# Causal attention with a top-2 expert layer on eight cores: all matmuls on the full 128 by 128 array, own rows handled apart, two output banks, and a new order of blocks and stages

## The chip, the cores and the metric

One Trainium2 chip, all eight cores, one launch. Each core computes an eighth of the result and no core talks to another. The metric is the device time in microseconds of the slowest core. TensorE is called PE here (PEld is its weight load), VectorE DVE, ScalarE ACT, GpSimd POOL, SyncE SP.

## The reference, cut to what matters

```python
B, N, DIM, HEADS, DH, EXPERTS, TOPK = 2, 1024, 128, 16, 64, 8, 2
sa, ca, ga, sb, cb, gb = split(silu(c) @ wmod)      # per batch, 6 x 128
h = layernorm(x) * (1 + ca) + sa
q = rope(h @ Wq) * DH**-0.5                         # 16 heads
k, v = split(h @ Wkv); k = rope(k)                  # one head, shared by all 16
P = softmax(causal(q @ k.T))                        # per head, 1024 x 1024
x = x + ga' * ((P @ v) @ Wo)
h = layernorm(x) * (1 + cb) + sb
probs = softmax(h @ gate_w.T); weights, chosen = top_k(probs, 2)
x = x + gb' * sum_e comb[e] * (h @ expert_w[e].T + expert_b[e])
```

ga' and gb' are the gates with their size held to at least 0.25. All inputs and the output are float32.

## The kernel before

Four cores share a batch. The 1024 rows of a batch are 8 blocks of 128; of each block a core owns 32 rows (OWN), so that causal work is the same on all. It computes keys and values of all 1024 rows, and queries, attention and experts for its 256 own rows. Four blocks of 32 own rows make a tile of 128; there are two tiles, blocks 0 to 3 and blocks 4 to 7.

Per block j (the work is named by it everywhere, `scores/j/m`, `turn/j/kb`, `pv/j/kb`), the 32 rows times 16 heads are 512 query columns, handled as 4 quads of 128:

- **scores** (L411): for each quad, queries stationary, keys moving, (j+1)*128 key columns. float32 accuracy comes from splitting each operand into a high and a low part in the rounded type fp32r: q_high*k_high + q_high*k_low in one matmul over 128 rows (q_high twice, keys high over low: `k_both`), then q_low*k_high over only 64 rows (`q_low[0:DH]`, an array tile of 64 by 128), and for the last 128 columns q_low together with 32 mask rows, a matmul over 96 rows. A job m is as many quads as fit two banks (`score_jobs`).
- **max** (DVE, L723), **exponential** with its sum (ACT, L579), **reciprocal** (DVE, L828), and the product P * 1/sum (POOL, L1013, called `inverse`).
- **turn** (PE, L507): for each block of keys kb up to j, four 128 by 128 transposes of P into one bank. ACT rounds it to `P_high` (L655), DVE makes `P_low` (L833). Six pairs in `UNSPLIT` are only copied (`P_whole`, L653).
- **pv** (PE): values times P_high (L426) and times P_low (L428) into one bank `O`; for an UNSPLIT pair one full-float32 product with a 64-column stationary operand (L423). There is one bank O: a block's first pv waits until ACT (`o_low`, L662) and DVE (L843) have taken the former block's output.
- per tile: **wo** (L517), second layernorm (DVE, one POOL power), **norm2T**, **router**, **top**, **weights**, **combT**, **bias**, **expert**, **mix** (tile 0 on POOL, L999 to L1006; tile 1 on DVE), and the store.

36 pairs (j, kb) are turned in all, 23 score jobs are computed. Before all this each half of the batch's rows (four blocks) goes through stats, normed, transposition `xT`, the modulated `hT`, `kv` and rope; own rows are copied out of the same transposition (`hT_own`, L610). The rope sum of tile 0's queries, which is written twice over (q_rows, 1024 columns), is POOL's (L993), that of the first keys DVE's (L788). The transposition `qT` makes 8 transposes for each half of a tile's heads, 32 in all.

Each engine has its order written out by hand (`ORDERS`), executes it strictly in that order and waits on semaphores. A `warm` stage on PE is a number of matmuls of ones whose result nobody reads (L438): 56 in all. PE's order before begins and goes on so (warm, n, count):

```python
("warm", 0, 13), ("mod", 0), ("xT", 0), ("warm", 1, 4), ("mod", 1), ("q", 0, 0), ("warm", 2, 1), ("q", 0, 1),
("kv", 0), ("xT", 1), ("qT", 0, 0), ("gates",), ("kT", 0), ("warm", 3, 4), ("q", 1, 0), ("kv", 1), ("scores", 0, 0),
("qT", 0, 1), ("q", 1, 1), ("warm", 4, 4), ("scores", 0, 1), ("scores", 1, 0), ("scores", 2, 0), ("warm", 5, 12),
("qT", 1, 0), ("scores", 2, 1), ("warm", 6, 7), ("scores", 3, 0), ("turn", 0, 0), ("scores", 3, 1), ("pv", 0, 0),
("warm", 7, 1), ("warm", 8, 4), ("kT", 1), ("turn", 1, 0), ("turn", 1, 1), ("qT", 1, 1), ("scores", 4, 0), ...
("pv", 7, 5), ("pv", 7, 6), ("pv", 7, 7), ("wo", 1), ("warm", 9, 6), ("norm2T", 1), ("router", 1), ...
```

`mod/1`, which needs the weight transfer `wmod`, stands ahead of `q/0/0` in it. SP issues twelve loads one after the other (x0, rope_k0, wq0, wq1, x1, rope_k1, wmod, wo, ...), ACT three (first, mask, rope_q).

Of the kernel before, what the change touches and what calls it, by code (L numbers as in the profile page):

```python
# [74 lines left out]
ORDERS = {  # L80
    "pe": [
        ("warm", 0, 13), ("mod", 0), ("xT", 0), ("warm", 1, 4), ("mod", 1), ("q", 0, 0), ("warm", 2, 1), ("q", 0, 1),
        ("kv", 0), ("xT", 1), ("qT", 0, 0), ("gates",), ("kT", 0), ("warm", 3, 4), ("q", 1, 0), ("kv", 1), ("scores", 0, 0),
        ("qT", 0, 1), ("q", 1, 1), ("warm", 4, 4), ("scores", 0, 1), ("scores", 1, 0), ("scores", 2, 0), ("warm", 5, 12),
        ("qT", 1, 0), ("scores", 2, 1), ("warm", 6, 7), ("scores", 3, 0), ("turn", 0, 0), ("scores", 3, 1), ("pv", 0, 0),
        ("warm", 7, 1), ("warm", 8, 4), ("kT", 1), ("turn", 1, 0), ("turn", 1, 1), ("qT", 1, 1), ("scores", 4, 0),
        ("turn", 2, 0), ("scores", 4, 1), ("turn", 2, 1), ("pv", 1, 0), ("scores", 4, 2), ("pv", 1, 1), ("turn", 2, 2),
        ("turn", 3, 0), ("scores", 4, 3), ("pv", 2, 0), ("pv", 2, 1), ("turn", 3, 1), ("pv", 2, 2), ("turn", 3, 2),
        ("scores", 5, 0), ("scores", 5, 1), ("turn", 3, 3), ("pv", 3, 0), ("turn", 4, 0), ("pv", 3, 1), ("pv", 3, 2),
        ("scores", 5, 2), ("turn", 4, 1), ("pv", 3, 3), ("turn", 4, 2), ("scores", 5, 3), ("turn", 4, 3), ("scores", 6, 0),  # L90
        ("wo", 0), ("turn", 4, 4), ("scores", 6, 1), ("pv", 4, 0), ("pv", 4, 1), ("scores", 6, 2), ("turn", 5, 0),
        ("turn", 5, 1), ("pv", 4, 2), ("scores", 6, 3), ("pv", 4, 3), ("turn", 5, 2), ("pv", 4, 4), ("turn", 5, 3),
        ("scores", 7, 0), ("norm2T", 0), ("turn", 5, 4), ("pv", 5, 0), ("pv", 5, 1), ("turn", 5, 5), ("pv", 5, 2),
        ("scores", 7, 1), ("turn", 6, 0), ("router", 0), ("turn", 6, 1), ("scores", 7, 2), ("pv", 5, 3), ("turn", 6, 2),
        ("pv", 5, 4), ("pv", 5, 5), ("scores", 7, 3), ("turn", 6, 3), ("turn", 6, 4), ("expert", 0), ("pv", 6, 0),
        ("turn", 6, 5), ("pv", 6, 1), ("pv", 6, 2), ("combT", 0), ("pv", 6, 3), ("turn", 6, 6), ("bias", 0), ("pv", 6, 4),
        ("turn", 7, 0), ("pv", 6, 5), ("pv", 6, 6), ("turn", 7, 1), ("turn", 7, 2), ("turn", 7, 3), ("pv", 7, 0),
        ("turn", 7, 4), ("turn", 7, 5), ("pv", 7, 1), ("pv", 7, 2), ("turn", 7, 6), ("pv", 7, 3), ("turn", 7, 7),
        ("pv", 7, 4), ("pv", 7, 5), ("pv", 7, 6), ("pv", 7, 7), ("wo", 1), ("warm", 9, 6), ("norm2T", 1), ("router", 1),
        ("expert", 1), ("combT", 1), ("bias", 1)],  # L100
    "act": [
        ("silu",), ("xT", 0), ("rows", 1), ("values", 0), ("xT", 1), ("qT", 0, 0), ("gates",), ("kT", 0), ("q", 1, 0),
        ("kv", 1), ("values", 1), ("scores", 0, 0), ("qT", 0, 1), ("q", 1, 1), ("scores", 0, 1), ("scores", 1, 0),
        ("scores", 2, 0), ("qT", 1, 0), ("scores", 2, 1), ("turn", 0, 0), ("scores", 3, 0), ("o", 0), ("scores", 3, 1),
        ("kT", 1), ("turn", 1, 0), ("qT", 1, 1), ("turn", 1, 1), ("turn", 2, 0), ("scores", 4, 0), ("turn", 2, 1),
        ("scores", 4, 1), ("o", 1), ("turn", 2, 2), ("scores", 4, 2), ("turn", 3, 0), ("scores", 4, 3), ("turn", 3, 1),
        ("o", 2), ("turn", 3, 2), ("turn", 3, 3), ("scores", 5, 0), ("turn", 4, 0), ("scores", 5, 1), ("turn", 4, 1),
# [977 lines left out]
```

## Time and profile before

| | |
|---|---|
| time, median of 3 runs | 137.64 us (137.08 to 137.91) |
| profiled execution, span of the slowest core (core 5) | 134.5 us |
| spans of the eight cores | 129.8 to 134.5 us |
| busy in the span | PE 116.6, DVE 79.5, ACT 71.0, POOL 68.4 us |
| mean granted PE clock of core 5 | 0.903 of full |

The profiled execution is given by its span alone, from the first to the last instruction of a core; the device time of the shown runs lies 3.1 us above it, which is the part around the span. All rows are from core 5. Times in them are microseconds from the start of the span.

### The profile page before, as it was taken

To read this page: it belongs to the slowest core of one execution; us is meant where nothing else is said; L and a number is where in the kernel's file an instruction comes from. 1 tells how busy PE (TensorE), PEld (TensorE's weight loads), DVE (VectorE), ACT (ScalarE), POOL (GpSimd) and SP (SyncE) were. 2 spreads that over 40 slices of the span, in tenths; PEclk is the share of its full clock that TensorE was granted. 3 is DMA by queue.
4 is the path that set the end of the run, shared out by engine and by line. 5 is a ranking of instruction groups with operands and counts; after the bars stand their busy time and mean duration, and the time that the engine had idled before them with its cause. 6 is when DMAs were issued, how large, how long until landed. Compare 5 with 4: busy or idle time off the path is not lost.

```text
span 134.5 us, 1648 instructions; the slowest of 8 cores (129.8 to 134.5 us)
## 1 busy us (share of the span) xinstructions
PE 116.6 (87%) x532; PEld 79.7 (59%) x532; DVE 79.5 (59%) x187; ACT 71.0 (53%) x148; POOL 68.4 (51%) x56
## 2 busy tenths in 40 slices
PE   5918893598999999889999999999999999987560
PEld 4615742567667766657857578677776477356320
DVE  0074379541543328593759499797987955433383
ACT  3185305338517337974554785669769847430110
POOL 2030839199999984913352419665465599000100
PEclk9985559959995999995599999999999999999996
DMA  4889500000000000000000000000000000000000
GB/s 56 261 242 273 189 0 2 0 0 0 5 0 0 0 2 0 0 0 0 5 0 0 0 0 0 5 0 0 0 0 0 2 7 0 20 0 0 2 0 20
DMA packets 4921, 3.67 MB, mean 27 GB/s; under 512 B 392, under 2 KB 4272, under 8 KB 4912
## 3 DMA queue, kind: packets, MB, share of 16 engines
q1 hardware_dynamic: 4448, 3.15, 8.1%
q10 hardware_dynamic: 464, 0.41, 1.6%
q8 instruction: 4, 0.07, 0.2%
q14 instruction: 5, 0.04, 0.1%
HBM read 3.43 MB, written 0.13 MB: 26 GB/s over the span
## 4 chain that ended last, share of the span: by engine, by line
PE 54%; issue 12%; DVE 11%; POOL 6%; DMA 5%; ACT 4%; SPq 4%; POOLq 0%; DVEq 0%; ACTq 0%
PE X L411 20%; PE X L507 8%; PE X L438 7%; DMA wmod_sb<-wmod_dram 5%; PE X L488 4%; PE O L426 4%; PE O L428 3%; POOL P L1013 3%; ACT P L579 3%; DVE k_rows L788 2%; SPq L363 2%; POOL y_all L1003 2%; DVE max_neg L723 2%; PE O L423 1%; PE X L496 1%
## 5 line engine op out<-in xcount | busy, mean ns | idle before, releaser
L1013 POOL TENSOR_TENSOR P<-P,recips 128x1024 f32<-128x1024 f32 (+4 forms) x23 | 34.8, 1522 | 28.7 <-DVE recips L828 28.6
L723 DVE TENSOR_REDUCE max_neg<-X 128x1 f32<-128x640 f32 (+7 forms) x23 | 22.7, 986 | 15.2 <-PE X L411 14.9
L579 ACT ACTIVATE P<-X,max_neg 128x128 f32<-128x128 f32 (+7 forms) x32 | 23.6, 742 | 9.6 <-DVE max_neg L723 9.4
L655 ACT CAST P_high<-X 128x512 fp32r<-128x512 f32 x30 | 17.5, 586 | 14.4 <-PE X L507 11.3
L833 DVE TENSOR_TENSOR P_low<-X,P_high 128x512 fp32r<-128x512 f32 x30 | 20.0, 681 | 7.7 <-ACT P_high L655 7.5
L507 PE MATMUL X<-first_sb,P 128*128 128x128 f32 x144 | 22.8, 290 | 0.2 <-ACT P_whole L653 0.2
L438 PE MATMUL X<-ones_r 128*128 128x512 f32 x56 | 21.7, 539 | 1.5 <-POOL ones_r L1029 1.5
L411 PE MATMUL X<-k_high,q_low 64*128 64x512 f32 (+4 forms) x72 | 22.7, 370 | 0.0
L507 PEld LDWEIGHTS X<-first_sb,P 128*128 128x128 f32 x144 | 17.2, 148 | 5.7 <-DVE P_low L833 2.2
L411 PEld LDWEIGHTS X<-k_high,q_low 64*128 64x128 f32 (+1 forms) x72 | 12.7, 189 | 12.7 <-issue 11.4
L438 PEld LDWEIGHTS X<-ones_r 128*128 128x128 f32 x56 | 14.0, 261 | 5.4 <-POOL ones_r L1029 1.5
L411 PE MATMUL X<-k_both,q_high 128*128 128x512 f32 (+3 forms) x48 | 15.8, 387 | 0.8 <-DVE k_both L801 0.6
L426 PE MATMUL O<-P_high,values 128*128 128x512 f32 x30 | 14.5, 482 | 0.0
L428 PE MATMUL O<-P_low,values 128*128 128x512 f32 x30 | 12.3, 410 | 0.0
L411 PEld LDWEIGHTS X<-k_both,q_high 128*128 128x128 f32 x48 | 8.7, 201 | 3.0 <-DVE k_both L801 0.8
L843 DVE TENSOR_TENSOR oT<-O,o_low 64x256 f32<-64x256 f32 x16 | 6.6, 415 | 2.0 <-ACT o_low L662 1.9
L947 POOL TENSOR_TENSOR rstd<-var_eps,minus_half 128x4 f32<-128x4 f32 x2 | 2.0, 1018 | 11.4 <-DVE var_eps L743 11.4
L819 DVE TENSOR_TENSOR q_low<-X,q_high 64x512 fp32r<-64x512 f32 x8 | 5.1, 676 | 4.2 <-ACT q_high L645 4.2
L496 PE MATMUL X<-first_sb,q_rows 128*128 128x128 f32 x32 | 4.2, 275 | 3.4 <-DVE values L793 3.1
L828 DVE RECIPROCAL recips<-sums 128x1 f32<-128x1 f32 (+2 forms) x23 | 3.6, 157 | 5.9 <-ACT P L579 5.8
L488 PE MATMUL X<-wq_sb,hT_own 128*128 128x512 f32 x8 | 6.5, 910 | 0.4 <-ACT P L579 0.4
L738 DVE BATCH_NORM_STATS2 stats<-x_sb 128x6 f32<-128x128 f32 x8 | 1.7, 280 | 8.5 <-DMA x_sb<-x_dram 8.5
(124 smaller groups left out, 152.9 us busy)
## 6 DMA issues: line engine op xcount, KB each, us to landing
x_sb<-x_dram SPq DMA_DIRECT2D x2, 256.0 KB, 7.6
rope_k<-table_k_dram SPq DMA_DIRECT2D x2, 256.0 KB, 7.7
wq_sb<-wq_dram SPq DMA_DIRECT2D x2, 256.0 KB, 8.6
wo_raw<-wo_dram SPq DMA_DIRECT2D x1, 512.0 KB, 8.1
we_raw<-expert_w_dram SPq DMA_DIRECT2D x1, 512.0 KB, 8.6
first_sb<-first_dram ACTq DMA_DIRECT2D x1, 256.5 KB, 4.5
wmod_sb<-wmod_dram SPq DMA_DIRECT2D x1, 256.0 KB, 7.1
rope_q<-table_q_dram ACTq DMA_DIRECT2D x1, 128.0 KB, 8.8
```

Source lines behind the costliest of these rows:

```text
L411: last = nc.tensor.matmul(to[:, c0:c1], stationary, moving, start=banks[n] not in banks[:n], stop=banks[n] not in banks[n + 1:])
L426: nc.tensor.matmul(O[:], values[:, kb].rearrange("p s d -> p (s d)"), P_high[n % RING][:], start=(kb == 0), stop=False)
L428: nc.tensor.matmul(O[:], values[:, kb].rearrange("p s d -> p (s d)"), P_low[n % RING][:], start=False, stop=(kb == j))\
L438: nc.tensor.matmul(to[:, 0:BANK], ones_r[:, 0:T], ones_r[:], start=True, stop=True)
L488: nc.tensor.matmul(to[:, 0:BANK], hT_own[:, u].rearrange("p j t -> p (j t)"), wq_sb[:, g * BANK:(g + 1) * BANK], start=True, stop=True).th ...
L507: last = nc.tensor.transpose(to[:, quad * T:(quad + 1) * T], P[:, PLACE[j] % WHOLE, quad, kb * T:(kb + 1) * T], ident_sb)
L579: last = nc.scalar.activation(P[:, at, quad, 0:width], from_[:, base:base + width], ACT.Exp, bias=max_neg[:, at, quad:quad + 1], accum_out ...
L655: nc.scalar.copy(P_high[n % RING][:], from_[:]).then_inc(probs_high, 1)
L723: nc.vector.tensor_reduce(to, chunks, AX.X, ALU.max, negate=True).then_inc(max_ready, 1)
L833: nc.vector.tensor_tensor(P_low[n % RING][:], X[AT[stage][0]][:], P_high[n % RING][:], ALU.subtract)\
L843: last = nc.vector.tensor_tensor(oT[e * DH:(e + 1) * DH, :, j % OWN_BLOCKS, :], high, low, ALU.add)
L1013: nc.gpsimd.tensor_tensor(P[:, at, q0:q1, 0:width], P[:, at, q0:q1, 0:width], recips[:, at, q0:q1].unsqueeze(2).to_broadcast([T, q1 - q0, ...
```

## The change

What differs, stage by stage:

1. Blocks are worked in the order 2, 3, 5, 7, 6, 4, 1, 0. Tiles are made of places in that order: tile 0 is blocks 2, 3, 5, 7, tile 1 is 6, 4, 1, 0. The host places the rows so.
2. Own rows are loaded apart (`x_own`), and normalised, transposed and projected as a third slot of two tiles; both tiles' queries come from it. `hT_own`'s copy is gone.
3. Scores: a quad's stationary operand `q_parts` holds q_high and q_low over one another; keys are stored twice over as `k_high` and twice over as `k_low`. Two matmuls over 128 rows each for all (j+1)*128 columns, and the mask as a third, over 128 rows and 128 columns, for each quad.
4. `UNSPLIT` has 2 pairs in place of 6, and those use a 128-column stationary operand. 4 more pairs get a P_low on DVE.
5. Two output banks O.
6. `qT` makes 4 transposes for each half of a tile's heads, 16 in all; q_rows has 512 columns in place of 1024. The sums `qadd/0/0`, `qadd/0/1` are DVE's, like `kadd/0`.
7. mask and constant rows: two small ACT copies in place of four operations.
8. Loads by partition in long rows, rope tables of three quarters the size, in two queues: SP and ACT as in `DMAS`.
9. 18 warm matmuls in place of 56. `mod/1` and `gates` stand later, `scale` is cut in two parts that stand later on POOL. New orders everywhere; turned P may also use the two-bank buffers 0 and 1.

```diff
-SEQUENCE = list(range(BLOCKS))
+SEQUENCE = [2, 3, 5, 7, 6, 4, 1, 0]
-UNSPLIT = {(2, 1), (3, 2), (6, 2), (7, 1), (7, 2), (7, 3)}
+UNSPLIT = {(2, 1), (0, 0)}
+    "pe": """
+        warm/0/10@3 mod/0@2 warm/1/3@3 xT/2@1 warm/2/2@3 q/0/0@0 xT/0@2 q/0/1@1 kv/0@2 q/1/0@3 qT/0/0@0 warm/3/1@3
+        xT/1@3 warm/4/1@1 kT/0@1 qT/0/1@3 kv/1@0 scores/2/0@1 scores/2/1@0 mod/1@2 warm/5/1@3 scores/3/0@1 kT/1@3
+        scores/3/1@0 q/1/1@2 turn/2/0@3 scores/5/0@1 turn/2/1@2 pv/2/0 turn/2/2@3 scores/5/1@0 qT/1/0@2 scores/5/2@1
+        pv/2/1 pv/2/2 scores/5/3@0 turn/3/0@2 scores/7/0@1 turn/3/1@3 turn/3/2@2 scores/7/1@0 pv/3/0 turn/3/3@3
+        scores/7/2@1 pv/3/1 qT/1/1@2 scores/7/3@0 gates@3 pv/3/2 turn/5/0@2 scores/6/0@1 turn/5/1@3 pv/3/3
...
+        turn/6/6@3 scores/0/0@1 pv/6/3 turn/4/0@2 wo/0@3 turn/4/1@0 pv/6/4 turn/4/2@3 pv/6/5 pv/6/6 pv/4/0 pv/4/1
+        turn/4/3@0 turn/4/4@1 turn/1/0@2 pv/4/2 turn/1/1@3 pv/4/3 pv/4/4 pv/1/0 turn/0/0@2 pv/1/1 norm2T/0@2 pv/0/0
+        router/0@3 expert/0@1 wo/1@0 combT/0@2 bias/0@1 norm2T/1@0 router/1@1 expert/1@0 combT/1@3 bias/1@2""",
+    "dve": """
+        stats/2 silu stats/0 normed/2 mod/0 normed/0 stats/1 qrope/0/0 qadd/0/0 krope/0 qrope/0/1 kadd/0 qadd/0/1
+        qlow/0/0 klow/0 vlow/0 qlow/0/1 max/2/0 max/2/1 recip/2/0 mod/1 recip/2/1 max/3/0 klow/1 max/3/1 recip/3/0
+        plow/2/0 max/5/0 recip/3/1 max/5/1 plow/2/2 recip/5/0 max/5/2 qlow/1/0 max/5/3 recip/5/1 plow/3/0 recip/5/2
...
+        plow/4/2 plow/4/3 plow/4/4 recip/0/0 plow/1/0 plow/1/1 o/4 o/1 o/0 top/0 weights/0 wo/1 normed2/1 mix/0
+        top/1 weights/1 mix/1""",
+    "pool": """
+        rstd/2 rstd/0 rstd/1 normed/1 qrope/1/0 krope/1 vlow/1 norm/2/0 norm/2/1 norm/3/0 norm/3/1 norm/5/0
+        qrope/1/1 norm/5/1 norm/5/2 norm/5/3 norm/7/0 norm/7/1 norm/7/2 norm/7/3 scale/1 norm/6/0 norm/6/1 consts
+        norm/6/2 norm/6/3 norm/4/0 norm/4/1 norm/4/2 norm/4/3 scale/0 rstd2/0 norm/1/0 norm/0/0 rstd2/1 mix/0""",
+DMAS = [
+    ("sp", "xo"), ("act", "first"), ("sp", "x0"), ("act", "wq0"), ("sp", "rope_q"), ("sp", "rope_k0"), ("act",
+    "wq1"), ("act", "small"), ("sp", "x1"), ("sp", "rope_k1"), ("sp", "mod1"), ("sp", "wo"), ("sp", "we"),
+    ("sp", "eb")]
...
                 for quad, base in places(j, m):
-                    queries = slice(quad * T, (quad + 1) * T)
-                    for c0 in range(0, (j + 1) * T, BANK):
-                        c1 = min(c0 + BANK, (j + 1) * T)
-                        parts.append((base + c0, base + c1, q_high[:, j, queries], high[:, c0:c1]))
-                    for c0 in range(0, j * T, BANK):
-                        c1 = min(c0 + BANK, j * T)
-                        parts.append((base + c0, base + c1, q_low[0:DH, j, queries], low[0:DH, c0:c1]))
-
-                    parts.append((base + j * T, base + (j + 1) * T, q_low[:, j, queries], low[:, j * T:(j + 1) * T]))
+                    queries = q_parts[:, place, quad * T:(quad + 1) * T]
+                    for keys in (high, low):
+                        for c0 in range(0, (j + 1) * T, BANK):
+                            c1 = min(c0 + BANK, (j + 1) * T)
+                            parts.append((base + c0, base + c1, queries, keys[:, c0:c1]))
+                    parts.append((base + j * T, base + (j + 1) * T, mask_pick[:].rearrange("p h t -> p (h t)"), mask_rows[:]))
...
             def pv(j, kb):
-                n = N_TURNED[j, kb]
-                if kb == 0 and PLACE[j] >= 1:
-                    pe.wait_ge(o_taken, PLACE[j])
+                n, o = N_TURNED[j, kb], O[PLACE[j] % 2]
+                if kb == 0 and PLACE[j] >= 2:
+                    pe.wait_ge(o_taken, PLACE[j] - 1)
...
                 if (j, kb) in UNSPLIT:
                     wait_taken(pe, ("turn", j, kb))
-                    nc.tensor.matmul(O[0:DH, :], values_whole[:, kb, :], P_whole[n % RING][:], start=False, stop=False).then_inc(products, 1)
+                    nc.tensor.matmul(o[:], both.bitcast(f32), P_whole[n % RING][:], start=(kb == 0), stop=(kb == j)).then_inc(products, 1)
...
+                elif name == "qlow":
+                    _, u, h = stage
+                    from_ = X[AT["qT", u, h][0]]
+                    for e in range(2):
+                        dve.wait_ge(q_highs[u][h], e + 1)
+                        rows, others = slice(e * DH, (e + 1) * DH), slice((1 - e) * DH, (2 - e) * DH)
+                        last = nc.vector.tensor_tensor(head_columns(u, h, e)[others], turned_heads(from_, rows),
+                                                       head_columns(u, h, e)[rows], ALU.subtract)
+                    last.then_inc(free_of(("qT", u, h)), 1)
```

In ACT's order each `o/j` (the copy of half an output bank to `o_low`, of which there is one) still waits until DVE has finished the `o` of the block before.

## Rows read from the trace of the kernel before

**Rows 1.** The page: PE's busy time, its slices, its granted clock in slices.

```profile
PE 116.6 (87%) x532; PEld 79.7 (59%) x532; DVE 79.5 (59%) x187; ACT 71.0 (53%) x148; POOL 68.4 (51%) x56
PE   5918893598999999889999999999999999987560
PEclk9985559959995999995599999999999999999996
```

**Rows 2.** Stretches: PE, PEld, DVE, ACT, POOL busy (count), granted clock, DMA share, GB/s.

```profile
0.00:31.00 31.00, 22.11 (x80) 15.92 (x80) 14.68 (x47) 12.46 (x18) 13.54 (x16) 0.78 0.41 111
...
25.00:57.00 32.00, 31.05 (x146) 22.93 (x146) 13.71 (x25) 18.43 (x52) 26.92 (x20) 0.89 0.00 1
...
57.00:68.00 11.00, 10.45 (x37) 7.42 (x38) 7.33 (x15) 6.82 (x15) 3.81 (x4) 0.69 0.01 1
68.00:120.00 52.00, 51.80 (x267) 33.90 (x267) 39.23 (x77) 34.78 (x66) 27.41 (x20) 1.00 0.01 2
...
55.00:60.00 5.00, 4.16 (x26) 2.79 (x23) 4.41 (x9) 4.18 (x10) 2.84 (x2) 1.00 0.00 0
```

**Rows 3.** The chain that ended last, first 25 us: start, length, what.

```profile
6.75 7.10 DMA wmod_sb<-wmod_dram
...
21.78 2.74 DVE k_rows L788
```

**Rows 4.** Instructions in order of time, the opening, of DVE, PE and POOL.

```profile
12.37 0.87 DVE L738 BATCH_NORM_STATS2 stats<-x_sb 128x6 f32<-128x128 f32 x4 [1.82 <-DMA x_sb<-x_dram]
...
31.12 0.30 PE L411 MATMUL X<-k_both,q_high 128*128 128x128 f32 x1
...
34.83 2.37 POOL L986 TENSOR_TENSOR q_rows<-q_cos,q_sin 128x1024 f32<-128x1024 f32 x1
```

**Rows 5.** The chain that ended last, 48 to 100 us, PE's pieces.

```profile
48.70 1.77 PE X L411 x6
...
71.01 2.23 PE X L411 x10
...
75.07 1.00 PE O L423 x2
...
81.59 1.83 PE X L517 x16
...
87.26 0.90 PE X L507 x8
...
88.39 0.23 PE O L428
88.63 1.21 PE X L411 x5
...
97.92 1.32 PE X L411 x5
```

**Rows 6.** Who waited for whom: in total, times, longest.

```profile
POOL P L1013 <- DVE recips L828: 28.6, 15, 4.1
...
PEld X L411 <- issue: 11.9, 45, 0.4
```

**Rows 7.** The page's costliest groups: busy, mean ns of one, idle before.

```profile
L1013 POOL TENSOR_TENSOR P<-P,recips 128x1024 f32<-128x1024 f32 (+4 forms) x23 | 34.8, 1522 | 28.7 <-DVE recips L828 28.6
L723 DVE TENSOR_REDUCE max_neg<-X 128x1 f32<-128x640 f32 (+7 forms) x23 | 22.7, 986 | 15.2 <-PE X L411 14.9
...
L833 DVE TENSOR_TENSOR P_low<-X,P_high 128x512 fp32r<-128x512 f32 x30 | 20.0, 681 | 7.7 <-ACT P_high L655 7.5
```

**Rows 8.** Instructions in order of time, the second layernorm of each tile and the end.

```profile
86.91 1.21 DVE L865 TENSOR_SCALAR normed<-x_own,mean_var,rstd 128x128 f32<-128x128 f32 x1
...
120.06 0.43 PE L428 MATMUL O<-P_low,values 128*128 128x512 f32 x1
...
125.83 0.34 DVE L865 TENSOR_SCALAR normed<-x_own,mean_var,rstd 128x128 f32<-128x128 f32 x1 [0.68 <-POOL rstd L959]
...
132.26 0.29 DVE L924 TENSOR_TENSOR out_sb<-out_sb,y_odd 128x128 f32<-128x128 f32 x1
```

More of the change, by code:

```diff
@@ new lines, with parsed @@
+DMAS = [
+    ("sp", "xo"), ("act", "first"), ("sp", "x0"), ("act", "wq0"), ("sp", "rope_q"), ("sp", "rope_k0"), ("act",
+    "wq1"), ("act", "small"), ("sp", "x1"), ("sp", "rope_k1"), ("sp", "mod1"), ("sp", "wo"), ("sp", "we"),
+    ("sp", "eb")]
+BUFFERS = 4
+FILLS = {"expert": 2, "warm": 0}
+def parsed(text):
+    out = []
+    for word in text.split():
+        word, _, buffer = word.partition("@")
+        name, *numbers = word.split("/")
+        out.append(((name, *map(int, numbers)), int(buffer) if buffer else None))
+    return out
@@ new lines, with ledger @@
+ORDER = {engine: [stage for stage, _ in parsed(text)] for engine, text in ORDERS.items()}
+def ledger():
+    at = {}
+    signals, frees, last = [0] * BUFFERS, [0] * BUFFERS, [None] * BUFFERS
+    for stage, n in parsed(ORDERS["pe"]):
+        if n is not None:
+            at[stage] = (n, signals[n], frees[n], last[n])
+            signals[n] += FILLS.get(stage[0], 1)
+            if stage[0] != "warm":
+                frees[n] += 1
+                last[n] = stage
+    return at
+AT = ledger()
@@ L172, with jobs_until, places, count_until @@
-AT = ledger()
-def build(nc, x, x_rows, first, wq, wo, gate, expert_w, expert_b, wmod, table_k, table_q, mask, out):
+def jobs_until(j, m):
+    return sum(len(score_jobs(i)) for i in SEQUENCE[:PLACE[j]]) + m + 1
+def places(j, m):
+    q0, q1, in_bank = score_jobs(j)[m]
+    return [(quad, (n // in_bank) * BANK + (n % in_bank) * (j + 1) * T) for n, quad in enumerate(range(q0, q1))]
+def count_until(n, kind):
+    return sum(kind(pair) for pair in TURNED[:n + 1])
+def split_here(pair):
+    return pair not in UNSPLIT and pair not in SPLIT_BY_POOL
@@ L176, in build, with split_by_pool, before, in_blocks @@
+def split_by_pool(pair):
+    return pair in SPLIT_BY_POOL
+def before(j, n):
+    return SEQUENCE[PLACE[j] - n]
+def in_blocks(u):
+    return slice(u * SLOTS, (u + 1) * SLOTS)
+def build(nc, x, x_own_rows, first, wq, wo, expert_w, expert_b, wmod, table_k, table_q, small, out):
     f32, f32r, u32 = mybir.dt.float32, mybir.dt.float32r, mybir.dt.uint32
@@ L676, in stage_ @@
                         .then_inc(router_exp, 1)
[L677 removed]
+                elif name == "expert":
                     for half in range(2):
@@ L898, in stage_ @@
                     u = stage[1]
+                    past = sum(v not in MIX_BY_POOL for v in range(u))
                     dve.wait_ge(comb_ready, u + 1)
```

872 lines of the change are left out of this document (407 added, 465 removed).

## The prediction

> **What bounds the kernel now.** I read the page first: PE is busy 87% of the span and no other engine passes 59%, but its clock slices show halves at the start and again between a third and a half of the span [rows 1]. The table of stretches tells three things apart. Up to 31 us little is done by anyone: this is the opening, and the first scores start at 31.1 us [rows 2, 4]. From 25 to 57 us PE looks full (31.0 of 32 us), but 32 of the 56 warm matmuls fall there and POOL is the one really working, 26.9 of 32 us [rows 2]. From 68 to 120 us PE is busy 51.8 of 52 us at the full clock and DVE 39.2: here PE sets the pace [rows 2]. The list of waits says the same from the other side: POOL waits 28.6 us in total for reciprocals, so it is fed by the others [rows 6]. The last product ends at about 120.5 us, the last addition at 132.5, the span at 134.5 [rows 8, 1]: a tail of 14.0 us of dependent small steps.
>
> So the time is opening 31.1 + attention 89.4 (31.1 to 120.5) + tail 14.0 = 134.5, and 3.1 around it.
>
> **The opening.** Before, PE waits in its order for the modulation weights until 13.9 us before it may project the first queries [rows 3]; their rope, a sum of two 1024-column operations on POOL, the key sum, and a second group of projections follow. After, `mod/1` is behind the first scores, the first projections need `first`, `xo` and `wq0`, which are first or second in their queues. What is late next is DVE's own order: `stats/1` stands ahead of `qrope/0/0` and waits for x1. That landed at 12.4 us before as fifth on SP [rows 4]; it is again fifth there, with some 1.8 MB ahead or beside it against 1.7, so I take 12.0. Three groups of statistics operations make it 13.5. Then DVE does two query ropes (four operations of 512 columns, each the 0.68 of such an operation [rows 7]) and the key rope (two of half the width, 0.7) = 3.4, three sums of 512 columns, `qlow/0/0` 1.3 and `klow/0` 0.6; kv, the transpositions and ACT's copies run beside these. A sum is 0.6 us alone. But before, `k_rows`, the same sum, took 2.74 us because a POOL operation that reads the same memory was under way; it went on when that ended [rows 3]. POOL will be at `normed/1`, `qrope/1/0` and `krope/1` in those us. So a sum costs 0.6 to 1.8; I take 1.3, near the middle of a POOL operation of 1.2: 3.9 for three. First scores at 13.5 + 3.4 + 3.9 + 1.3 + 0.6 = 22.7 us; with the sums at 0.6, 20.6; at 1.8 and each step behind another 25.
>
> The Trainium skill, "SBUF — State Buffer", section "Who interferes with whom", says that a DVE instruction with two SBUF inputs and a GpSimd instruction that reads SBUF exclude each other for a whole instruction. The 2.74 us row agrees. By that rule all three moved sums would stand at the upper end, and the start at 24 us rather than 22.7.
>
> **Scores.** PE's pieces in the chain of waits give the price per quad: 0.88 us for block 3 (1.77 for two), 1.11 for block 5, 1.21 for block 6, 1.32 for block 7 [rows 5]. The columns streamed are 1024, 1536, 1792 and 2048; a 512-column product of pv costs 0.23 [rows 5], so 1792 columns should cost about 0.8. Each quad thus carries 0.4 to 0.47 us that is no streaming. It stands at the change from the 128-row to the 64-row array tile and back: the weight load of L411 sat idle 11.9 us in 45 pieces with nothing that the profile shows to wait for [rows 6]. With all tiles alike, a quad costs 0.23 for 512 columns, in proportion below that, and 0.11 at least for any matmul, which is a transpose's price (0.90 for 8 [rows 5]): block 7 4*0.23+0.11 = 1.03, block 6 0.92, block 5 0.81, block 4 0.79, block 3 0.57, block 2 0.46, blocks 1 and 0 0.35 and 0.33. Times 4 quads: 21.0 us in all. Blocks 4 to 7 alone go from about 19.5 to 14.2. The mask's 32 extra matmuls (0.11 each, 3.5 us) are in that sum. If the stall stayed, the bound on the other side is 0.45 per quad, 32 quads, 14.4 us more.
>
> The Trainium skill, "TensorEngine Tiling (Array Packing)", section "Theoretical Speedup", speaks against the change: a contract dimension of 64 or less may run up to twice as fast by row tiles. No pair of 64-row products overlaps usefully here, since a 96-row one follows each; by that rule the low products of blocks 4 to 7 would already cost some 2.4 us less than by columns, and the gain would be that much smaller.
>
> **Other PE work.** 36 turned pairs at 0.45 [rows 5] = 16.2. An UNSPLIT product costs 1.00 for two instructions [rows 5], a split one 0.46: 34*0.46 + 2*1.00 = 17.6, against 19.8 before; 2.2 us less on PE, and 4*0.6 = 2.4 us more on DVE [rows 7] for the P_low that now exist. Half the query transposes go, 16*0.11 = 1.8. Between first scores and last pv there are also wo/0 1.83 [rows 5], kT, two qT and gates 0.45 each, a query projection 1.1 and mod/1 0.6: 5.4. PE: 21.0 + 16.2 + 17.6 + 5.4 = 60.2 us.
>
> **DVE in the same stretch.** Maxima 21 (23 of 0.99, less the overlap of neighbours), 34 P_low at 0.6 = 20.5, seven outputs at 0.83 = 5.8, three qlow 3.6, klow and vlow 1.0, reciprocals 2.3, `mod/1` 2.0, second layernorm of tile 0 1.4 [rows 7, 8]: 57.6 us. DVE, idle a quarter of the time when PE was full, becomes as loaded as PE.
>
> **POOL.** The products with 1/sum are 34.8 us [rows 7] and unchanged. From the end of `vlow/1` (about 23.5) `norm/2` to `norm/7` with `qrope/1/1` are 24 us; it hands over block 7 at 52 if never starved. PE reaches `turn/7/0` at 22.7 + 29.6/0.92 = 55. So POOL is hidden by 3 us. Before, it had 4.7 us of weight scaling and doubled query sums (2.37 each [rows 4]) ahead of these; now scaling is later and the sums half as long.
>
> **How PE and DVE fit together.** Two output banks take the wait for `o` off PE at block ends; the ends in rows cost it almost nothing from 68 us on, so I book nothing for them. With loads of 60.2 and 57.6 neither can run full. Bounds: PE full as in 68:120, 60 us; or busy 0.83 as in 55:60 [rows 2], 72 us. I take 0.92, nearer the full stretch but with a ramp of scores, maximum, exponential and product before the first turn: 65.3 us. Last pv at 88.0. The warm matmuls removed are fillers of waits and give nothing back themselves. PE's clock: it fell to a mean 0.69 in 57:68 after a slack stretch and stood at 1.00 from 68 to 120 [rows 2]; I book the full clock from the first scores on, since the order mixes scores and pv evenly.
>
> **The tail.** Before 14.0. Now `o/4`, `o/1`, `o/0` form a chain through one o_low, ACT 0.55 + DVE 0.83 each, of which about 0.4 sticks out; router and expert of tile 0 stand ahead of `wo/1`, about 0.6 more. Then tile 0's `mix` on POOL starts right after `rstd2/1` with a 1024-column operation (1.9 us, the widest of the group whose mean is 1.52 [rows 7]), just when `normed2/1` wants to read. That step took 0.34 with POOL idle and 1.21 with POOL at work [rows 8]; here up to 1.9, I take 1.5 more. Tail 16.5 (15 to 18). The cover of `mix/0`, which lay beside pv before, is gone, but it ends before tile 1's mix.
>
> **Sum.** 22.7 + 65.3 + 16.5 = 104.5 us of span, + 3.1 = 107.6 us, against 134.5 and 137.64.
>
> **The rivals.**
> - *Loose fit.* PE and DVE take turns waiting, or the opening's sums and x1 come late: 24 + 72 + 16.5 + 3.1 = 115.6. For it: the even loads, and a single DVE queue in which one early wait blocks all. Against: DVE at 0.75 cost a full PE nothing [rows 2], so the buffers do decouple them. Chance 0.22.
> - *The stalls are not the array's shape.* If they belong to the new stationary operand of each matmul, they stay: 107.6 + 14.4*0.95 = 121. Against: pv and turns also load new weights each time and show none. Chance 0.06.
> - *The clock, on the other side.* With most warm matmuls gone, PE is granted the half clock after each wait. At the 0.69 of 57:68 throughout, 60.2 becomes 87 and the time 130. It is slower than before when the attention takes over 95 us, a mean clock under 0.63. For it: each slack piece before 60 us was followed by a low slice [rows 1]; against: 1.00 for 52 us without one warm matmul. Chance of 115 to 137 by it 0.05, over 137 0.03.
> - *Better fit.* Sums unblocked, PE nearly full: 20.6 + 60.5 + 15 + 3.1 = 99. Chance 0.08.
> - *The operand layout does not do what it says* (a store or copy with another stride slower on ACT or DVE): `qlow` and `qhigh` are 8 pairs, at double price 4 us, inside the range.
>
> My own case keeps 0.56 and covers 101 to 112. Adding the loose fit and the stalls that stay, the range 101 to 121 holds about 0.84. A measurement here tells a change from none at about 1%. Faster by over 1%: 0.96; within 1%: 0.01; slower: 0.03.
>
> **What would show it.** The weight load's idle at the scores' line near nothing; a quad of block 7 at about 1.03; first scores near 22.7 and the DVE sums at 1 us or more when POOL is at work; DVE over 85% and PE about 92% busy from there to the last pv near 88; `norm/7/3` done before PE asks; clock 1.00 from about 25 us; `normed2/1` over 1 us. I would be wrong if the clock is low in the attention, or if a first wait in DVE's order (x1, `mod/1`'s weights) holds the opening beyond 26 us.

## The result: 115.19 us against 137.69

| | before | after |
|---|---|---|
| median (lowest to highest), 4 runs each | 137.69 (137.08 to 137.91) | 115.19 (114.24 to 116.01) |
| ratio, with its 95% interval | | 0.8351 (0.825 to 0.8451) |
| profiled execution, span of the slowest core | 134.5 | 113.3 (core 0), of 115.06 us device time |
| spans of the eight cores | 129.8 to 134.5 | 109.2 to 113.3 |
| opening, to the first scores | 31.1 | 23.8 (core 5: 22.7) |
| attention, to the end of the last pv | 89.4 | 72.0 (core 5: 69.3) |
| tail | 14.0 | 17.5 (core 5: 17.2) |

The kernel became 22.5 us faster. Medians here and below are those of all runs, while each ratio is formed from the fast runs alone (of the four after, 116.01 was a slow one). The time is inside the predicted range, and 7.6 us above the predicted 107.6. It is outside the 101 to 112 that the prediction's own case covers: the range holds it only because it takes in rivals. The number is that of the rival *loose fit* (115.6), but its mechanism isn't what the runs show. It pays to read two cores of the profile after, the slowest and the quickest, since they differ by 4.1 us in one execution:

```profile
core 0: 113.3 us, clock 0.880
...
core 5: 109.2 us, clock 0.950
```

**The page**, answering [rows 1, 7]. Core 0; first the busy times, then PE's slices and granted clock, then the groups that [rows 7] shows of before.

```profile
PE 95.5 (84%) x488; PEld 73.1 (65%) x488; DVE 86.6 (76%) x198; ACT 64.0 (56%) x142; POOL 63.3 (56%) x54
PE   5936996499999999998899999999999598943960
PEclk9999599755558999999999999999999999997555
...
L956 POOL TENSOR_TENSOR P<-P,recips 128x1024 f32<-128x1024 f32 (+4 forms) x22 | 34.6, 1585 | 16.0 <-DVE recips L784 15.9
L679 DVE TENSOR_REDUCE max_neg<-X 128x1 f32<-128x768 f32 (+7 forms) x22 | 22.5, 1025 | 5.1 <-PE X L387 5.0
...
L789 DVE TENSOR_TENSOR P_low<-X,P_high 128x512 fp32r<-128x512 f32 x34 | 22.6, 684 | 3.1 <-ACT P_high L620 2.9
...
L387 PEld LDWEIGHTS X<-k_high,q_parts 128*128 128x128 f32 x48 | 9.0, 213 | 2.0 <-issue 1.3
```

PE has 21 us less to do, DVE 7 us more, and POOL waits 16 us instead of 29. The last row is the weight load of the scores: of the 11.9 us that the scores' weight loads sat idle without a visible cause [rows 6], 1.3 are left. The clock slices show a low piece at a quarter of the span and one at its end.

**Stretches**, answering [rows 2]: PE, PEld, DVE, ACT, POOL busy (count), granted clock, DMA share, GB/s. First core 0:

```profile
20.00:25.00 5.00, 3.54 (x16) 3.34 (x17) 4.32 (x7) 2.53 (x7) 1.74 (x2) 0.63 0.00 0
25.00:30.00 5.00, 5.00 (x20) 4.81 (x20) 2.94 (x7) 2.69 (x9) 4.50 (x5) 0.50 0.00 0
30.00:35.00 5.00, 5.00 (x17) 4.17 (x16) 3.40 (x10) 1.94 (x5) 1.67 (x2) 0.51 0.00 0
35.00:95.00 60.00, 56.79 (x350) 46.26 (x349) 51.77 (x94) 47.04 (x101) 41.20 (x28) 1.00 0.00 1
...
105.00:114.00 9.00, 4.51 (x7) 1.52 (x7) 4.66 (x20) 0.65 (x3) 1.19 (x3) 0.50 0.05 15
```

and core 5 of the same execution:

```profile
25.00:30.00 5.00, 4.90 (x30) 3.87 (x28) 4.39 (x14) 3.02 (x9) 3.95 (x5) 1.00 0.00 0
30.00:35.00 5.00, 3.81 (x24) 2.76 (x23) 4.00 (x7) 4.33 (x12) 3.08 (x3) 1.00 0.01 3
...
24.00:95.50 71.50, 66.81 (x403) 53.53 (x404) 61.68 (x123) 52.91 (x119) 47.12 (x34) 1.00 0.00 1
```

From 25 to 35 us core 0 runs at the lower of the clock's two levels, 1.2 GHz: PE is busy all the time and does 37 matmuls where core 5 does 54 with pauses. From 35 to 95 us all cores run at the full clock, PE 0.95 busy and DVE 0.86. So PE is the fuller engine, on both cores.

**The chain**, answering [rows 3, 5]: start, length, what.

```profile
17.46 1.41 DVE k_rows L743
18.87 1.67 DVE q_rows L769
...
22.11 2.05 PE X L454 x8
24.16 3.31 PE X L387 x12
...
29.70 2.03 PE X L387 x6
...
56.34 0.88 PE X L387 x5
...
60.33 1.11 PE X L387 x5
...
104.89 3.61 PE X L518 x4
```

A quad of blocks 4 to 7 is five matmuls now. At the full clock the chain has two of block 6, 0.88 and, behind a wait of PE, 1.11 (1.21 before, booked 0.92). None of block 7 stands in the chain; in PE's own order of time one runs from 48.07 to the start of the next product at 49.13:

```profile
48.07 0.70 PE L387 MATMUL X<-k_high,q_parts 128*128 128x512 f32 x2
...
49.13 0.44 PE L408 MATMUL O<-P_high,values 128*128 128x512 f32 x1
```

That is 1.06 (1.32 before; booked 1.03). Measured in this way, from start to start, block 6 takes 0.94 to 0.97, block 5 0.83 (booked 0.81), block 4 0.77 to 0.83 (0.79). At the low clock two quads of block 3 take 2.03, booked 2 * 0.57; and the last expert product (L518) takes 3.61, where tile 0's took 1.96. The pieces at `k_rows` and `q_rows` show what a sum costs DVE beside POOL; both second layernorms (L812) stand in the chain too, with 2.06 and 1.92 us.

**Around the two layernorms**, answering [rows 8]: instructions in order of time, of POOL, DVE and PE.

```profile
86.28 2.06 DVE L812 TENSOR_SCALAR normed<-x_own,mean_var,rstd 128x128 f32<-128x128 f32 x1
...
89.00 0.50 PE L413 MATMUL O<-P_low,values 128*128 128x512 f32 x1 [1.47 <-DVE P_low L789]
...
86.37 1.90 POOL L956 TENSOR_TENSOR P<-P,recips 128x1024 f32<-128x1024 f32 x1
...
101.24 1.90 POOL L943 TENSOR_TENSOR y_all<-y_all,comb 128x1024 f32<-128x1024 f32 x1
...
101.31 1.91 DVE L812 TENSOR_SCALAR normed<-x_own,mean_var,rstd 128x128 f32<-128x128 f32 x1 [0.68 <-POOL rstd L900]
```

Each time a 1.90 us POOL operation begins within 0.1 us of `normed`, and `normed`, 0.34 us alone [rows 8], ends when it ends. At 86 us the next P_low comes late by it and PE idles 1.47 us; at 101 us it stands in the open.

### The profile page after: what moved, and what is told of

It is laid out like the page before. It is cut to its first block, busy times and chain, and to the rows that moved or that the text cites. A ratio compares the mean times of both kernels' runs of the same rounds, so it can differ in the third digit from the quotient of the medians.

```text
span 113.3 us, 1588 instructions; the slowest of 8 cores (109.2 to 113.3 us)
## 1 busy us (share of the span) xinstructions
PE 95.5 (84%) x488; PEld 73.1 (65%) x488; DVE 86.6 (76%) x198; ACT 64.0 (56%) x142; POOL 63.3 (56%) x54
## 4 chain that ended last, share of the span: by engine, by line
PE 50%; DVE 23%; issue 10%; ACT 7%; DMA 5%; POOL 1%; SPq 0%; ACTq 0%; DVEq 0%; POOLq 0%
PE X L387 15%; PE X L484 9%; DMA x_sb<-x_dram 5%; PE O L413 4%; PE O L408 4%; PE X L468 4%; DVE P_low L789 4%; DVE max_neg L679 4%; DVE q_parts L776 4%; DVE normed L812 4%; PE X L518 3%; PE X L454 3%; ACT P L553 2%; ACT P_high L620 2%; PE X L493 2%
## 5 line engine op out<-in xcount | busy, mean ns | idle before, releaser
L679 DVE TENSOR_REDUCE max_neg<-X 128x1 f32<-128x768 f32 (+7 forms) x22 | 22.5, 1025 | 5.1 <-PE X L387 5.0
L553 ACT ACTIVATE P<-X,max_neg 128x384 f32<-128x384 f32 (+7 forms) x32 | 23.7, 752 | 4.1 <-DVE max_neg L679 3.9
L620 ACT CAST P_high<-X 128x512 fp32r<-128x512 f32 x34 | 19.4, 590 | 9.0 <-PE X L484 7.4
L387 PE MATMUL X<-k_high,q_parts 128*128 128x512 f32 (+3 forms) x48 | 17.6, 422 | 0.3 <-ACT P L553 0.3
L387 PE MATMUL X<-k_low,q_parts 128*128 128x512 f32 (+3 forms) x48 | 15.7, 381 | 0.0
L408 PE MATMUL O<-P_high,values 128*128 128x512 f32 x34 | 15.6, 458 | 0.0
L387 PEld LDWEIGHTS X<-k_high,q_parts 128*128 128x128 f32 x48 | 9.0, 213 | 2.0 <-issue 1.3
L387 PEld LDWEIGHTS X<-k_low,q_parts 128*128 128x128 f32 x48 | 9.6, 213 | 1.0
L421 PE MATMUL X<-ones_r 128*128 128x512 f32 x18 | 7.3, 525 | 1.7 <-POOL ones_r L972 1.3
L413 PEld LDWEIGHTS O<-P_low,values 128*128 128x128 f32 x34 | 6.5, 190 | 3.0 <-DVE P_low L789 2.4
L387 PE MATMUL X<-mask_rows,mask_pick 128*128 128x128 f32 x32 | 8.2, 257 | 0.0
L387 PEld LDWEIGHTS X<-mask_rows,mask_pick 128*128 128x128 f32 x32 | 7.2, 224 | 1.1
```

Of the source, the lines that this page charges most:

```text
L387: last = nc.tensor.matmul(to[:, c0:c1], stationary, moving, start=banks[n] not in banks[:n], stop=banks[n] not in banks[n + 1:])
L408: nc.tensor.matmul(o[:], both, P_high[n % RING][:], start=(kb == 0), stop=False)
L413: nc.tensor.matmul(o[:], both, P_low[n % RING][:], start=False, stop=(kb == j)).then_inc(products, 1)
L421: nc.tensor.matmul(to[:, 0:BANK], ones_r[:, 0:T], ones_r[:], start=True, stop=True)
L553: last = nc.scalar.activation(P[:, at, quad, 0:width], from_[:, base:base + width], ACT.Exp, bias=max_neg[:, at, quad:quad + 1], accum_out ...
L620: nc.scalar.copy(P_high[n % RING][:], from_[:, 0:COLS]).then_inc(probs_high, 1)
```

## The experiments

All ran three rounds (the last five) beside the kernel before, whose medians in these sessions were 137.5 to 137.9 us. The kernel after was not run again beside them, and its own runs lie 1.8 us apart, so that a difference of about 1 us from its 115.19 isn't clear. Two questions were asked. Does the array's shape make the scores quicker, or something else in the edit? And what sets the pace of the kernel after: PE's own work and its clock, or DVE and the wait for it (the loose fit)? In each expectation A and B name what is set against what in that run.

**The shape put back.** In the kernel after, the mask product over 32 rows and, in a second kernel, over 64, in place of 128.

```diff
- ... mask_pick[:].rearrange("p h t -> p (h t)"), mask_rows[:]))
+ ... mask_pick[0:32].rearrange("p h t -> p (h t)"), mask_rows[0:32]))
```

> Of the changed kernel only the mask product is altered: 32 rows in place of 128 (the rows left out are zeros in the stationary operand, the result is the same), so that each of the 32 quads has one matmul on a 32 by 128 array tile. Theory A (the array's shape costs): each quad grows by 0.35 to 0.5 us, a block 7 quad from 1.06 to about 1.45; PE gets 11 to 16 us more work and, being nearly full, the time rises by 8 to 15 us, to about 125. Rival B (the stalls of before belonged to the new stationary operand, or to the number of products per quad): the quads stay and the time stays at 115 within 1%.

> The same with 64 rows, the tile shape that the kernel before used for its low products. Theory A: the same growth as with 32 rows, since it is the change of shape that costs and not the number of rows; time about 125. Rival B: no change. A growth in between would mean that the price depends on the shape.

Measured 125.78 us (ratio to before 0.9203, 0.9043 to 0.9363) and 126.15. One product of 128 columns for each quad, less data than before, and 10.6 us are gone. From the list of waits of the first, and from PE's order of time a quad of block 7:

```profile
PEld X L387 <- issue: 9.1, 25, 0.7
```

```profile
54.55 0.70 PE L387 MATMUL X<-k_high,q_parts 128*128 128x512 f32 x2
...
55.91 0.50 PE L408 MATMUL O<-P_high,values 128*128 128x512 f32 x1
```

The idle time of the weight load is back. From start to start, which takes in the way back to 128 rows, the quad takes 1.36 us where it took 1.06. All quads cost more: 0.2 to 0.35 us each at the full clock, and 0.5 at the low one (block 2 1.34 in place of 0.85). With 32 and with 64 rows they cost the same.

What that does to the time is seen on the quickest and the slowest core with 64 rows:

```profile
core 0: 114.3 us, clock 0.945
...
core 5: 124.2 us, clock 0.853
```

Core 0 ran at 1.00 from 20 us to the last pv, like core 5 of the kernel after (109.2 us). Its scores take 31.0 us of PE in place of 22.0, and PE idles 1.8 us in place of 4.7: the span is 5.1 us longer. Core 5 stood at the low clock from 20 to 35 us and for some us more, and its scores take 36.1 us, against 25.2 on core 0 of the kernel after. So about half of the 10.6 us is the products themselves, by the core whose clock didn't fall, and the rest goes with a clock that stays low longer on most cores. Why the clock does so isn't shown.

**The shape alone changed.** The kernel before, with its low products over 96 rows in place of 64. Its output differs in that the mask is added to every block.

```diff
- parts.append((base + c0, base + c1, q_low[0:DH, j, queries], low[0:DH, c0:c1]))
+ parts.append((base + c0, base + c1, q_low[:, j, queries], low[:, c0:c1]))
```

> The kernel before with one edit: its low products of the scores go over 96 rows (q_low with its mask rows) in place of 64, so they stand in the tile group of the others; the causal mask is thereby added to every block of keys, and the output is another one. Columns and number of products are those of before. Theory A (the array's shape costs, and PE sets the pace after 57 us): the idle of the scores' weight loads goes from 12 us to under 3, a block 6 quad from 1.21 to about 0.85, and the 16 quads of blocks 4 to 7 give 5 to 7 us of time, to 131 to 133; the small blocks give nothing. Rival B (the stalls come with something else): 137.7 within 1%.

Measured 125.79 us (125.16 to 126.73), 11.7 less than before, from one line. A stretch of it, to be held against [rows 2], and two pieces of its chain (a quad of block 6 and one of block 7), against [rows 5]:

```profile
57.00:68.00 11.00, 10.94 (x60) 7.57 (x59) 8.89 (x18) 8.97 (x19) 5.83 (x5) 1.00 0.01 1
```

```profile
74.50 0.83 PE X L411 x5
...
87.48 0.94 PE X L411 x5
```

The forecast of 131 to 133 was too careful. It gained in three places. A quad of block 6 takes 0.83 us where it took 1.21, and one of block 7 0.94 where it took 1.32; the small blocks before 57 us are done sooner (its `turn/0/0` starts at 45.9 us, before at 50.3); and the clock that fell to 0.69 in 57:68 [rows 2] stayed at 1.00. From start to start all scores take 20.3 us of PE where they took 31.1: 6.7 less in blocks 4 to 7, 4.1 less in blocks 0 to 3. So over half of the whole change's 22.5 us comes with the shape of the array tile, the clock's part in it included.

**DVE relieved.** P_low made for 256 of 512 columns (the rest are zeros set by POOL at the start, so half of each low product adds nothing).

```diff
- nc.vector.tensor_tensor(P_low[n % RING][:], X[AT[turned][0]][:, 0:COLS], P_high[n % RING][:], ...
+ nc.vector.tensor_tensor(P_low[n % RING][:, 0:COLS // 2], X[AT[turned][0]][:, 0:COLS // 2], ...
```

> Leaves out half of P_low: DVE's subtraction covers 256 of the 512 columns, the rest of P_low stays zero. DVE is relieved of 34 times 0.27 = 9 us between the first scores and the last pv, PE's work is the same. Theory A (PE sets most of the pace, its own work there is 64 us rather than the 60 of the prediction): the time falls by 1 to 3 us. Rival B (DVE sets the pace in turns, the loose fit): it falls by 4 us or more.

Measured 114.01 us (0.8248, 0.8088 to 0.8407). P_low fell from 684 to 420 ns, 9.0 us in all, and the kernel gained 1.2 at most, where rival B wanted 4 or more. DVE isn't the pace.

**PE relieved.** The mask products left out (scores of later keys then count).

```diff
- parts.append((base + j * T, ..., mask_pick[:]..., mask_rows[:]))
```

> Leaves out the causal mask (the 32 mask products), so the last block's upper part is not masked; all else is as in the changed kernel. PE is relieved of 32 times 0.06 to 0.11 = 2 to 3.5 us between the first scores and the last pv. If PE sets the pace the time falls by nearly as much, 2 to 3 us; if DVE does, by under 1 us.

Measured 113.89 us (0.8315, 0.8188 to 0.8442): -1.3, between the two forecasts and within the spread. From start to start the scores take 20.7 us of PE on core 5 where they took 22.0, so that the products cost less than was booked and what was taken off PE came back in the time; by itself this run doesn't decide.

**The copies of P.** Four of the pairs that got a P_low made UNSPLIT again, which takes 4 P_low off DVE and puts a full-float32 product on PE.

```diff
- UNSPLIT = {(2, 1), (0, 0)}
+ UNSPLIT = {(2, 1), (0, 0), (3, 2), (6, 2), (7, 1), (7, 3)}
```

> Four more pairs (3,2), (6,2), (7,1), (7,3) are multiplied whole: PE gets 4 times 0.54 = 2.2 us more, DVE 4 times 0.6 = 2.4 us less. If PE sets the pace in the attention the time rises by 1.5 to 2.5 us; if DVE does it falls by about 2; if both do in turns it stays within 1 us.

Measured 115.13 us (0.8392, 0.8244 to 0.854), nothing by itself; its cores' clocks in the profile were higher (0.93 to 0.98 against 0.88 to 0.96), which could hide an effect of 1 us. So it was run again on top of the next kernel, where the clock is nearly the same in both (below).

**The clock.** 17 warm matmuls more: seven before `xT/2`, four behind `kT/0`, six ahead of `norm2T/1`.

```diff
- warm/0/10@3 mod/0@2 warm/1/3@3 xT/2@1 ... kT/0@1 qT/0/1@3 ... bias/0@1 norm2T/1@0
+ warm/0/10@3 mod/0@2 warm/1/10@3 xT/2@1 ... kT/0@1 warm/6/4@3 qT/0/1@3 ... bias/0@1 warm/7/6@2 norm2T/1@0
```

> 17 more warm matmuls: 7 before the own rows' transposition, 4 after kT/0 while PE waits for the query sum, 6 in the tail before norm2T/1. Theory A (the slowest core is the one that is granted the half clock longest between 20 and 35 us and again after 104 us): the clock of these stretches rises on the slow cores, the spread of the cores' spans shrinks from 4 us to under 2, and the time falls by 2 to 4 us, to 111 to 113. Rival B (other waits hold those stretches, the clock costs nothing): within 1 us, or up to 1 us slower where a warm matmul stands ahead of work.

Measured 112.11 us (0.8143, 0.7999 to 0.8287), 3.1 less. Stretches on its slowest core:

```profile
25.00:30.00 5.00, 4.90 (x32) 4.27 (x31) 4.39 (x14) 3.02 (x9) 3.95 (x5) 1.00 0.01 3
...
95.00:105.00 10.00, 8.06 (x28) 4.50 (x27) 6.88 (x25) 2.06 (x6) 5.34 (x6) 0.72 0.03 8
```

All eight cores show 1.00 from 20 to 35 us; in the kernel after one did, six showed 0.77 to 0.89 and core 0 0.54. The six matmuls in the tail didn't work on the cores that set the time: five of eight fell to 0.67 to 0.83 in 95:105, and the last expert product still took 3.76 us there. The three groups of warm matmuls weren't tried apart.

> The version with 17 more warm matmuls, which holds the full clock from 20 us on all cores and takes 112.1 us, and in it the four more pairs multiplied whole: PE 2.2 us more work, DVE 2.4 less. Now the clock does not differ between the two. Theory A (PE sets the pace): 1 to 2 us slower, 113.1 to 114.2. Rival B (both in turns): within 0.7 us.

Warm, with the four pairs UNSPLIT: 113.44 us, 1.3 slower than warm (113.03 at the lowest against warm's 112.49 at the highest). The clock is alike from 20 to 95 us but for one core (0.95 up to 35 us). DVE work taken off and PE work put on costs time: PE sets the pace.

**The two layernorms.** `normed2/0` two P_low later in DVE's order, and POOL's mix made to wait for `normed2/1`.

```diff
- plow/4/0 recip/1/0 normed2/0 plow/4/1 o/6 plow/4/2
+ plow/4/0 recip/1/0 plow/4/1 o/6 plow/4/2 normed2/0
...
  elif name == "mix":
+     pool.wait_ge(normed2_ready, 2)
```

> DVE's normed2 steps no longer meet a POOL operation: normed2/0 stands three P_low later in DVE's order, and POOL's mix/0 waits until normed2/1 is done. Theory A (they waited for POOL, 2.06 and 1.91 us in place of 0.34): each is back at 0.34 to 0.35, PE's 1.5 us wait for a P_low near 87.5 us goes, the tail is 1.5 us shorter; time down 2.5 to 3.5 us, to about 112. Rival B (the long durations are only how such a step is recorded, or its place is not on the path): under 1 us.

Measured 112.91 us (0.8209, 0.803 to 0.8388): -2.3, a little less than forecast. `normed` of both tiles, in order of time:

```profile
91.25 0.34 DVE L812 TENSOR_SCALAR normed<-x_own,mean_var,rstd 128x128 f32<-128x128 f32 x1
...
102.20 0.34 DVE L812 TENSOR_SCALAR normed<-x_own,mean_var,rstd 128x128 f32<-128x128 f32 x1 [0.68 <-POOL rstd L900]
```

Both are back at 0.34, and the 1.47 us that PE idled at the late P_low are gone.

**An earlier first score.** On PE `scores/2/0` ahead of `qT/0/1` and `kv/1`; on DVE `qlow/0/0` and `klow/0` ahead of the second query sum.

```diff
- kT/0@1 qT/0/1@3 kv/1@0 scores/2/0@1 scores/2/1@0
+ kT/0@1 scores/2/0@1 qT/0/1@3 kv/1@0 scores/2/1@0
- kadd/0 qadd/0/1 qlow/0/0 klow/0 vlow/0
+ kadd/0 qlow/0/0 klow/0 qadd/0/1 vlow/0
```

> DVE makes qlow/0/0 and klow/0 ahead of the second query sum, and PE takes scores/2/0 ahead of qT/0/1 and kv/1. Theory A (the queue of DVE and then kv/1 at the half clock hold the first scores): first scores at 20.5 to 21.5 us in place of 24.2, the time down by 1 to 2.5 us, less than the start gains, since the second job of block 2 comes later. Rival B (the opening's end does not matter, the first product with 1/sum is held by POOL or by the second job): within 0.7 us.

Measured 114.31 us (0.8302, 0.8149 to 0.8454): first scores at 21.6 us on the slowest core, 2.2 earlier, and 0.9 gained, within the spread. The second job of block 2 doesn't come earlier: it starts at 26.0 there, 25.6 before this edit. What PE waits for ahead of it is the second half of the queries on six cores (`q_parts`, 0.96 to 1.20 us), and ACT's copy of `kv/1` on the other two (0.77).

**Put together.** First all three edits, with eight warm matmuls ahead of `norm2T/1` in place of six, then warm and lock without the reordered opening and with six.

> The three helpful edits together: warm matmuls, normed2 kept off POOL's operations, scores/2/0 and its operands ahead in the opening. If they are independent the gains add, 3.1 + 2.3 + 0.9, to about 109; if the clock edit and the opening edit give the same microseconds, 110 to 110.5.

> warm and lock together, without the reordered opening of best. Theory A (gains of warm, -3.1 us, and of lock, -2.3, come from different stretches: the half clock of 20-35 us, and the two collisions of normed2 with POOL): 109.8 to 110.6 us, the clock 1.00 from 20 to 95 us on every core as in warm, both normed2 at 0.34, the last pv about 1.5 us earlier than in warm's 91.4. Theory B (lock gained mainly by the state of the clock in its runs, or the time saved is taken up by the next wait): 111.5 to 112.5, with normed2 at 0.34 all the same. If the opening's new order is what let the clock fall in best, the stretch 25-30 us shows 1.00 here against 0.66-0.73 there.

Measured 111.94 us (111.6 to 112.77) and **110.81 us** (110.3 to 110.97, ratio 0.8027, 0.7989 to 0.8064). All three together are worse than two. In the profile of all three the clock, which warm had held, is low again,

```profile
25.00:30.00 5.00, 5.00 (x24) 4.24 (x25) 4.44 (x10) 2.49 (x9) 4.48 (x5) 0.68 0.01 3
```

and the same stretch of the two together:

```profile
25.00:30.00 5.00, 4.88 (x30) 4.29 (x31) 4.40 (x11) 3.02 (x9) 4.27 (x5) 1.00 0.02 3
35.00:95.00 60.00, 58.27 (x355) 46.88 (x354) 50.85 (x104) 46.30 (x101) 39.44 (x28) 1.00 0.00 1
95.00:105.00 10.00, 7.79 (x22) 3.78 (x20) 5.13 (x24) 2.29 (x7) 5.35 (x6) 0.67 0.03 8
```

The early scores put a wait of 1.20 us on PE at 24.9 us (`q_parts`, DVE), and six of eight cores then had 0.66 to 0.73. With warm and lock alone all eight have 1.00 from 20 to 95 us, and PE is 58.3 of 60 us busy. But that clock costs little: PE comes to the experts of tile 0 at 91.9 us on the slowest core of all three, at 91.7 on the slowest of the two. The rest lies behind, at the warm matmuls of the tail. First the two together (core 0), then all three (core 5):

```profile
97.20 0.35 DVE L812 TENSOR_SCALAR normed<-x_own,mean_var,rstd 128x128 f32<-128x128 f32 x1 [0.68 <-POOL rstd L900]
...
97.47 2.08 PE L421 MATMUL X<-ones_r 128*128 128x512 f32 x6
99.35 0.41 PE L499 MATMUL X<-first_sb,normed 128*128 128x128 f32 x1
```

```profile
97.71 3.14 PE L421 MATMUL X<-ones_r 128*128 128x512 f32 x8
100.65 0.41 PE L499 MATMUL X<-first_sb,normed 128*128 128x128 f32 x1
```

`normed2/1` is ready at 97.55, and `norm2T/1` (L499) begins 1.8 us later, behind six warm matmuls. With eight it begins 2.9 us after the layernorm is ready (97.73). So the two extra ones alone make 1.1 us on these cores, as much as three edits lose against two. Four cores of all three had the low clock in the tail (0.67 to 0.70 from 95 to 105), one of the two together; which of the edits did that, and what the early scores would be worth without the two extra warm matmuls, isn't shown. The same six explain why of lock's 2.3 us only 1.3 came on top of warm's 3.1: lock ends the second layernorm 1.6 us sooner, and the warm matmuls, which had been hidden behind it, now stand in the open. In lock, which has none there, `norm2T/1` begins within 0.1 us of the layernorm's end (102.54 and 102.60). Warm and lock without the warm matmuls in the tail weren't run.

Seven cores of the two together end at 106.3 to 107.9 us; the slowest, core 0, at 109.1, and it is the one with 0.67 in the tail. This is the fastest version that was run, 4.4 us below the change as it was made.

The two output banks and the new order of blocks weren't tried apart, since each rests on the other; nor were own rows apart. What those edits are worth singly is open, and so is what came of taking out the warm matmuls between the first scores and the last pv, 8.6 us of PE's time before (core 5) and 0.6 after (core 0).

## Why the prediction was right, and where it was wrong

The quickest core makes it easy, as its clock stood at 1.00 to the last pv. Its three parts are 22.7, 69.3 and 17.2 us, where 22.7, 65.3 and 16.5 were predicted.

- **Opening: right at the full clock, 1.1 us short at the low one.** 22.7 us on core 5. The sums took 1.52, 1.49 and 1.75 us beside POOL, booked 1.3, inside the bounds and nearer the upper one; x1 landed at 11.3, booked 12.0, and the two make up for each other. Each sum ends 0.54 or 0.55 us after the POOL operation that it met, as those end at 15.01, 18.33 and 20.00. Here the rule of the Trainium skill, "SBUF — State Buffer", section "Who interferes with whom", agrees with the rows to the full length of a POOL operation. On core 0 `kv/1`, eight matmuls ahead of the first scores, ran 2.05 us at the low clock (1.13 on core 5).
- **Scores: right.** Booked 21.0 us. On core 5 the time from one PE start to the next, less idle before it, adds up to 22.0 at L387. The stall is gone, and both experiments on the shape show that it was the shape. The one line alone gave 11.7 us, where the quads of blocks 4 to 7 were booked to go from 19.5 to 14.2 (measured 20.6 to 13.9): it also makes the small blocks' quads 4.1 us quicker and keeps the clock up, which no term had. The rival *stalls not the array's shape* is out, and of the gain that the Trainium skill, "TensorEngine Tiling (Array Packing)", section "Theoretical Speedup", allows a contract dimension of 64 or less, the runs show nothing: a lone 64-row or 32-row product cost more than a 128-row one.
- **Turns and pv: the step that was mis-sized.** The sum took a split product pair at 0.46, twice the 0.23 of one in the chain [rows 5]. That price holds only behind another product. By the same start-to-start sum on core 5, turns are 15.2 us (booked 16.2), the 68 split products 19.4 (booked 15.6), that is 0.57 a pair, the UNSPLIT ones 1.4 (booked 2.0). All other work beside scores, turns and pv is 6.5 (booked 5.4). One pair behind a turn, then one behind a pair:

```profile
65.49 0.48 PE L408 MATMUL O<-P_high,values 128*128 128x512 f32 x1
65.81 0.39 PE L413 MATMUL O<-P_low,values 128*128 128x512 f32 x1
66.04 0.60 PE L484 MATMUL X<-first_sb,P 128*128 128x128 f32 x4
...
69.25 0.39 PE L413 MATMUL O<-P_low,values 128*128 128x512 f32 x1
69.48 0.40 PE L408 MATMUL O<-P_high,values 128*128 128x512 f32 x1
69.72 0.39 PE L413 MATMUL O<-P_low,values 128*128 128x512 f32 x1
```

  The first takes 0.32 + 0.23 us, the second 0.24 + 0.23. In the kernel before the pairs from 68 to 120 us also average 0.55, (7.8 + 6.4) / 26 by the same sum; the row that was picked was the cheapest of its kind.
- **Fit of PE and DVE: right.** 64.6 us of PE work instead of 60.2, and 4.7 idle: 0.93 busy, predicted 0.92. Of the idle, 0.9 us is at the first turn, 1.5 at the late P_low, 0.9 in two waits for `q_parts` and P_low. The *loose fit* had PE busy at 0.83 with DVE taking turns; taking 9 us off DVE gave 1.2, and taking some off at PE's cost lost 1.3. Its number came true, its mechanism did not.
- **The clock: wrong.** "I book the full clock from the first scores on", and the warm matmuls that were removed "give nothing back themselves": both terms stood at nothing. Core 0 ran 20 to 35 us at 0.54, and adding 17 warm matmuls gave 3.1 us. The row that was argued from, 52 us at full clock [rows 2], is of a PE that had no pause; the opening after is full of them. The low clock makes most of the 4.1 us between the quickest core and the slowest, and so about as large a piece of the 7.6 as the split products. The rival *clock on the other side* had this mechanism at some seven times the price. Why core 0 fell to 0.54 and core 5 stayed at 1.00 in one execution stays open.
- **POOL: right, but narrowly.** `norm/7/3` ends at 60.4 us, and PE asks for it at about 62.2, in the second half of a group of eight transposes that starts at 61.79. All is later than booked by 7 to 8 us, and the margin is 1.8 us, not 3.
- **The tail: +1.0.** `normed2/1` took 1.91, booked 1.5 more than 0.34: right. Not booked was the low clock, 3.61 to 3.76 us for the last expert product at L518 instead of 1.96.
- **Not foreseen:** `normed2/0` meets POOL as well, 2.06 us, with PE idle for 1.47 of it.
- **Around the span:** 3.1 was booked, the difference of a span and a median; in the profiled execution it was 115.06 - 113.3 = 1.8.

So 107.6 goes to 115.1 like this: core 5's PE work +4.4, idle -0.4, its tail +0.7, the difference from the quickest to the slowest core +4.1 (low clock for the most part), around the span -1.3; that is 115.1, and nothing is left.
